# Layer 1 attention over heads: fp32 stacks of 24 rows in four partition blocks instead of bf16 stacks of 104 rows

### Which function is being tuned?

```python
x = x + attn0(layernorm(x)) + tree0(layernorm(x))   # layer 1, over all 1024 tokens of the sequence
x = x + attn1(layernorm(x)) + experts(layernorm(x)) # layer 2

def attn0(x):
    qkv = (x @ W_qkv + b_qkv).reshape(B, S, 16, 48)
    q, k, v = qkv[..., :16], qkv[..., 16:32], qkv[..., 32:]
    scores = einsum('bshd,bsgd->bshg', q, k) / 4    # heads against heads, inside one token
    attn = softmax(scores, axis=-1)
    return einsum('bshg,bsgd->bshd', attn, v).reshape(B, S, 256) @ W_out + b_out
```

### Which lines change?

Queries and keys stay fp32 and go to DRAM as they are. The stacks have, in each of four blocks of 32 partitions, 16 rows of one quarter of the tokens and 8 mask rows; a buffer holds a pair of tiles, and there are three. The mask rows are built once by GpSimd (`own_q`, `own_k`) and copied into the buffers by VectorE, where DMAs through DRAM laid them before. The store follows `qk0` directly in the sync engine's queue, and the loads of a pair, eight DMAs, take the place in the order that the split had. TensorE goes over four row blocks in turn, each into a bank of its own, in part ALONE, and over two in turn otherwise.

```diff
-ROWS_0 = ROWS + TG
-MX = GT * MAXR
+ROWS_0 = DK + TG
+QUAD = H * UT
+MX = Q4 * MAXR
+WIDE, NARROW = 4, 2
...
-    order += [("split0", 0, u) for u in sides] * even + [("low0", 0, j) for j in tiles] * odd
+    order += [("stack0", 0, chunk)] * even + [("low0", 0, j) for j in tiles] * odd
...
+ALONE_SET = frozenset(ALONE)
+
+
+def at_once(kind, n):
+
+    j = n // Q4
+    return WIDE if all((kind, 0, Q4 * j + c) in ALONE_SET for c in range(Q4)) else NARROW
...
-        KS0, QS0 = [take([CH, Q4, H, UT], BF16)], [take([CH, Q4, H, UT], BF16)]
-        XF0 = [take([CH, Q4, KD, UT]) for _ in range(2)]
-        parts0 = [take([CH, Q4, 3, KD, UT], BF16) for _ in range(2)]
+        KS0, QS0 = ([take([CH, QUAD]) for _ in range(3)] for _ in range(2))
+        XF0 = [take([Q4, CH, KD, UT]) for _ in range(2)]
...
+        def group(stack_, n, b):
+
+            j, c = divmod(n, Q4)
+            rows_ = stack_[buffer0(j)][32 * c:32 * c + ROWS_0, j % CH, :]
+            return rows_.rearrange("p (n b) -> p b n", b=Q4)[:, b, :]
...
-                if kind == "split0":
+                if kind == "qk0":
                     ch, side = divmod(n, 2)
-                    sp.wait_ge(s["split_ready"], n + 1)
-                    sp.dma_start(scr_qk0[ch, side].rearrange("j c a d h b t -> (d h) (j c a) (b t)"),
-                                 parts0[side].rearrange("p j c a b t -> p (j c a) (b t)")).then_inc(s[("partsq_stored", "partsk_stored")[side]], 16)
+                    sp.wait_ge(s["qk_whole"], n + 1)
+                    sp.dma_start(scr_qk0[ch, side].rearrange("c j d h b t -> (d h) (c j) (b t)"),
+                                 XF0[side].rearrange("p c j b t -> p (c j) (b t)")).then_inc(s[("q0_stored", "k0_stored")[side]], 16)
...
-                    ch, j = divmod(n, CH)
-                    buf = buffer0(n)
-                    sp.wait_ge(s["partsq_stored"], 16 * (ch + 1))
-                    sp.wait_ge(s["partsk_stored"], 16 * (ch + 1))
-                    if ch == 1:
-                        sp.wait_ge(s["low_done"], 2)
-                    elif ch > 1:
-                        sp.wait_ge(s["e0_scored"], Q4 * (LAST_IN_PLACE[n] + 1))
-                    for dst, side in ((KS0[buf], 1), (QS0[buf], 0)):
-                        part = lambda p, k: scr_qk0[ch, side, j, :, p:p + k].rearrange("c a d h b t -> (a d) c (h b t)")
-                        load_runs(dst[:, j, :, :, :].rearrange("p c h t -> p c (h t)"), side == 1, part, stack_0[n])
-                    if n == 0:
-                        sp.wait_ge(s["own_loaded"], 2 * 16)
-                        copy_rows(1, s["rows_copied1"])
-                    elif n == 1:
-                        sp.wait_ge(s["low_done"], 2)
-                        for to in range(CH, 2 * CH):
-                            copy_rows(to, s["rows_copied2"])
+                    buf = n % 3
+                    sp.wait_ge(s["own_rows"], 2 * (buf + 1))
+                    if n >= 3:
+                        sp.wait_ge(s["e0_scored"], Q4 * CH * (n - 2))
+                    for side, stack_ in ((0, QS0), (1, KS0)):
+                        sp.wait_ge(s[("q0_stored", "k0_stored")[side]], 16 * (n + 1))
+                        for c in range(Q4):
+                            sp.dma_start(stack_[buf][32 * c:32 * c + DK, :, :],
+                                         scr_qk0[n, side, c].rearrange("j d h b t -> d j (h b t)")).then_inc(stack_0[n], 16)
...
+            step.did(G.memset(own_q[:, :, :], 0.0))
+            for c in range(Q4):
+
+                step.did(G.affine_select(out=own_q[:, :, :], in_=own_q[:, :, :], compare_op=ALU.not_equal, fill=1.0,
+                                         base=-(32 * c + DK), pattern=[[-1, TG], [0, Q4]], channel_multiplier=1))
+            G.tensor_scalar(own_k[:, :, :], own_q[:, :, :], -NEG, NEG, ALU.mult, ALU.add).then_inc(s["own_ready"], 1)
...
+            def own_rows(buf):
+                for stack_, own in ((QS0, own_q), (KS0, own_k)):
+                    to = stack_[buf].rearrange("p j (h t) -> p (j h) t", h=H)
+                    V.tensor_copy(to, own[:, :, :].rearrange("p t b -> p (t b)").unsqueeze(1).to_broadcast([P, CH * H, UT])).then_inc(s["own_rows"], 1)
+
+            dve.wait_ge(s["own_ready"], 1)
+            own_rows(0)
...
-                elif kind == "split0":
-
-                    side = n % 2
-                    dve.wait_ge(s["qk_evac"], n + 1)
-                    to = [parts0[side][:, :, :, PART_AT[side][p], :, :].rearrange("p j c k t -> p (j c) (k t)") for p in range(3)]
-                    whole = XF0[side].rearrange("p j c k t -> p (j c) (k t)")
-                    step.did(V.tensor_tensor(whole, whole, to[0], ALU.subtract))
-                    step.did(V.tensor_copy(to[1], whole))
-                    V.tensor_tensor(to[2], whole, to[1], ALU.subtract).then_inc(s["split_ready"], 1)
+                elif kind == "qk0" and n == 1:
+                    own_rows(1)
+                    own_rows(2)
...
-                    act.wait_ge(s["qk_whole"], n + 1)
-                    A.copy(parts0[side][:, :, :, PART_AT[side][0], :, :].rearrange("p j c k t -> p (j c) (k t)"),
-                           XF0[side].rearrange("p j c k t -> p (j c) (k t)")).then_inc(s["qk_evac"], 1)
...
-                    if n % Q4 == 0:
-                        pe.wait_ge(stack_0[n // Q4], 16 * STACK_DMAS)
-                        rows_of = n // Q4
-                        if rows_of == 0:
-                            pe.wait_ge(s["own_loaded"], 2 * 16)
-                        elif rows_of == 1:
-                            pe.wait_ge(s["rows_copied1"], 2 * 16)
-                        elif rows_of == CH:
-                            pe.wait_ge(s["rows_copied2"], 4 * 16)
-                    for c in range(Q4):
-                        last = M.matmul(PS[:, BANK[event], c * P:(c + 1) * P], quad_columns(QS0, ROWS_0, n, c),
-                                        quad_columns(KS0, ROWS_0, n, c), start=True, stop=True)
-                    last.then_inc(s["m0_scored"], 1)
+                    m = at_once(kind, n)
+                    if n % m:
+                        continue
+                    if n % (CH * Q4) == 0:
+                        pe.wait_ge(stack_0[n // (CH * Q4)], 16 * STACK_DMAS)
+                    for u in range(n + 1, n + m):
+                        for sem, count in bank_reads((kind, 0, u)):
+                            pe.wait_ge(sem, count)
+                    for b in range(Q4):
+                        for u in range(n, n + m):
+                            last = M.matmul(PS[:, BANK[kind, 0, u], b * P:(b + 1) * P], group(QS0, u, b), group(KS0, u, b),
+                                            start=True, stop=True)
+                            if b == Q4 - 1:
+                                last.then_inc(s["m0_scored"], 1)
...
-                    j, b = divmod(n, Q4)
-                    if b == 0:
-                        pe.wait_ge(s["nr0_ready"], j + 1)
+                    m = at_once(kind, n)
+                    if n % m:
+                        continue
+                    if n % Q4 == 0:
+                        pe.wait_ge(s["nr0_ready"], n // Q4 + 1)
                     if n == 0:
                         pe.wait_ge(s["pick_ready"], 1)
-                    for c in range(Q4):
-                        to = PS[:, BANK[event], c * P:(c + 1) * P]
-                        M.matmul(to, quad_columns(KS0, ROWS_0, n, c), quad_columns(QS0, ROWS_0, n, c), start=True, stop=False)
-                        last = M.matmul(to, pick[:, Q4 * c + b:Q4 * c + b + 1].to_broadcast([P, P]), nrT[j % 2], start=False, stop=True)
-                    last.then_inc(s["e0_scored"], 1)
+                    for u in range(n + 1, n + m):
+                        for sem, count in bank_reads((kind, 0, u)):
+                            pe.wait_ge(sem, count)
+                    for b in range(Q4):
+                        for u in range(n, n + m):
+                            c = u % Q4
+                            to, of_c = PS[:, BANK[kind, 0, u], b * P:(b + 1) * P], slice(32 * c, 32 * c + MX)
+                            M.matmul(to, group(KS0, u, b), group(QS0, u, b), start=True, stop=False)
+                            last = M.matmul(to, pick[of_c, c, b:b + 1].to_broadcast([MX, P]), nrT[n // Q4 % 2][of_c, :],
+                                            start=False, stop=True)
+                            if b == Q4 - 1:
+                                last.then_inc(s["e0_scored"], 1)
```

More of the change, by code:

```diff
@@ L150, in slot @@
     of("clow0", i - 2)
-    if i + 1 >= TB - CH:
-        of("stack0", i + 1)
     of("vg0", i + 1)
@@ L165, in slot @@
     of("vload0", i + 1)
-    if CH <= i + CH < TB - CH:
-        of("stack0", i + CH)
     return order
@@ L248, in orders @@
     alone = enter(first) + [("weights0", 0, 0)] + low(first) + [("weights0", 0, 1)]
```

(64 more changed lines are left out.)

### What does the profiler show before the change?

How to read it: one execution, slowest core, us unless ns; L and a number is a source line. 1 busy time by engine, 2 the same in 40 slices (tenths; PEclk the granted TensorE clock), 3 DMA queues, 4 the chain that set the end, 5 groups by cost and what they waited for, 6 DMA issues and landing times.

```text
span 371.3 us, 6230 instructions; the slowest of 8 cores (362.1 to 371.3 us)
## 1 busy us (share of the span) xinstructions
PE 295.6 (80%) x2276; PEld 225.0 (61%) x2276; DVE 218.5 (59%) x465; ACT 171.7 (46%) x324; POOL 117.2 (32%) x207
## 2 busy tenths in 40 slices
PE   1274195398589629999999999999988989898995
PEld 0263195397488629878887888966655444444355
DVE  2363075278368516385467698579775768676023
ACT  3151055364537515155464366434234657575760
POOL 4052316105262652446266653434450000000000
PEclk9995589586879868899999999999999999999898
DMA  7648769896882998504355525991004800000001
GB/s 134 134 89 193 188 105 139 195 205 113 180 148 38 166 188 205 89 4 104 85 131 123 127 86 169 193 280 58 0 0 94 181 2 2 2 2 0 2 2 57
DMA packets 81408, 39.09 MB, mean 105 GB/s; under 512 B 58037, under 2 KB 76090, under 8 KB 80994
## 3 DMA queue, kind: packets, MB, share of 16 engines
q1 hardware_dynamic: 78850, 34.99, 45.4%
q10 hardware_dynamic: 2304, 3.67, 4.3%
q0 software_dynamic: 224, 0.03, 0.2%
HBM read 29.32 MB, written 9.22 MB: 104 GB/s over the span
## 4 chain that ended last, share of the span: by engine, by line
PE 50%; DMA 14%; DVE 13%; SPq 10%; issue 7%; ACT 6%; ACTq 1%
PE PS L1133 25%; DMA scr_qk<-piece 7%; PE PS L1337 5%; PE PS L1295 4%; PE PS L1319 4%; DMA piece<-scr_qk 3%; DVE nmp L908 3%; PE PS L1191 2%; SPq L556 2%; SPq L530 2%; DVE piece L738 2%; DMA scr_c<-piece 1%; SPq L549 1%; PE PS L1210 1%; DMA piece<-scr_c 1%
## 5 line engine op out<-in xcount | busy, mean ns | idle before, releaser
L1133 PE MATMUL PS<-xb,piece 128*128 128x512 f32 (+1 forms) x336 | 81.5, 391 | 8.7 <-DVE xb L738 8.1
L1133 PEld LDWEIGHTS PS<-xb,piece 128*128 128x128 f32 x336 | 59.4, 207 | 18.9 <-DVE xb L738 8.5
L908 DVE TENSOR_REDUCE nmp<-PS 128x1 f32<-128x512 f32 (+1 forms) x96 | 53.4, 596 | 26.1 <-PE PS L1298 23.8
L1104 ACT ACTIVATE piece<-PS 128x1024 f32<-128x1024 f32 (+3 forms) x64 | 42.4, 705 | 17.0 <-PE PS L1322 8.6
L1133 PE MATMUL PS<-piece,piece 128*128 128x512 f32 (+1 forms) x216 | 45.7, 356 | 0.0
L1191 PE MATMUL PS<-piece,piece 104*128 104x128 bf16 x128 | 16.8, 297 | 33.4 <-DMA piece<-scr_qk 23.7
L837 DVE TENSOR_REDUCE nm<-PS 128x4 f32<-128x512 f32 x32 | 20.0, 684 | 36.9 <-PE PS L1191 36.9
L725 POOL TENSOR_TENSOR piece<-piece,piece 128x512 fp32r<-128x512 f32 x20 | 30.1, 1505 | 32.9 <-ACT piece L1070 32.9
L1133 PEld LDWEIGHTS PS<-piece,piece 128*128 128x128 f32 x216 | 35.2, 197 | 4.7
L1191 PEld LDWEIGHTS PS<-piece,piece 104*128 104x128 bf16 x128 | 14.1, 121 | 35.0 <-issue 23.6
L1295 PE MATMUL PS<-piece,piece 103*128 103x512 bf16 (+1 forms) x96 | 31.0, 349 | 1.7 <-DVE nmp L908 1.5
(11 more groups left out here) (158 smaller groups left out, 522.7 us busy)
## 6 DMA issues: line engine op xcount, KB each, us to landing
scr_qk<-piece SPq DMA_DIRECT2D x8, 384.0 KB, 7.8
piece<-scr_qk SPq DMA_DIRECT2D x16, 192.0 KB, 3.8
piece<-in_w_gate SPq DMA_DIRECT2D x10, 256.0 KB, 3.7
piece<-in_w_up SPq DMA_DIRECT2D x10, 256.0 KB, 4.0
piece<-in_w_down SPq DMA_DIRECT2D x10, 256.0 KB, 5.1
piece<-scr_qk SPq DMA_DIRECT2D x16, 128.0 KB, 3.7
piece<-scr_v SPq DMA_DIRECT2D x8, 256.0 KB, 3.7
piece<-scr_cmb ACTq DMA_DIRECT2D x8, 256.0 KB, 4.7
```

The lines of the kernel that those rows point to most:

```text
L908: V.tensor_reduce(nmp[:, hh, i, part:part + 1], PS[:, BANK[event], 0:a_width(i, part)], AX.X, ALU.max).then_inc(s["a_maxed"], 1)
L1104: A.activation(PT[n % 2][:, 2 * p:2 * p + 2, 0:w], PS[:, 2 * p:2 * p + 2, 0:w], ACT.Exp, scale=SCALE).then_inc(s["p_ready"], 1)
L1133: last = M.matmul(to, left(a, k), right(z, k), start=start and n == 0, stop=stop and n + 1 == len(passes))
```

### How fast was the old version?

| what | value |
|---|---|
| time, median of 3 runs (lowest, highest) | 372.65 us (371.36, 395.51) |
| profiled execution, slowest core (fastest) | 371.3 us (362.1) |
| granted clock of TensorE, mean by core | 0.908 to 0.925 |
| TensorE busy, whole span | 295.6 us (80%) |
| VectorE, ScalarE busy | 218.5 us, 171.7 us |
| DMA packets, of them under 512 B | 81408, 58037 |
| store of query or key parts: number, size, median to landing | 8, 384 KB, 7.8 us |
| one stack load: queue's time to issue, median | 0.43 us |
| share of the chain: store of the parts, loads of the stacks | 7%, 3% |

### Did it help?

Run time went down by 2.5%.

The changed kernel takes 363.32 us (median of 4 runs, 362.78 to 364.66) against 372.96 us before in the same runs: a ratio of 0.9745, with a 95% interval of 0.970 to 0.979. That is 9.6 us less where 22 us less had been forecast. The profiled execution spans 361.6 us on its slowest core, and 347.8 us on its fastest.

What follows compares the result with a forecast made beforehand. The prediction took layer 1's pairs of tiles to be bound by waits for queries and keys through DRAM. First pair 7 us earlier, second, third and fourth 6 each, 3 given back: minus 22 us, so 350 us, range 338 to 366.

Steps and rivals of the forecast that it cites:

- The start of the first pair: Layer 1's first pair of tiles, waiting for queries and keys to go through DRAM: forecast to start 7 us earlier.
- The second pair: Layer 1's second pair of tiles, waiting for queries and keys through DRAM: forecast 6 us earlier.
- The third and fourth pair: Layer 1's later pairs: 6 us earlier each, from 7 us of store hidden or halved, less later maxima and issues.
- 3 us are given back where TensorE fills up behind: TensorE's work behind the pairs' waits: 3 us of the gain forecast to be lost where that engine fills up.
- the price of the products: Layer 1's products on TensorE: 16 fp32 ones about 1 us in fours, 1.8 us in twos; gain 1 to 2 us a tile.
- The strongest case against: TensorE's row groups do not overlap: 16 products take 3.5 us, about 25 us more, 18 us of waits return: 380 us.

### Why was the prediction wrong, and in which step?

The main cause of the measured outcome: about 29 us were won before TensorE's queue filled up, since queries, keys and mask rows no longer hold it up, and about 20 us of these were given back in the stretch behind, where TensorE is nearly full, mostly because the fp32 products of queries with keys (24 rows each) read their operands with a stride of 16 bytes and go only in twos there. (In fours and in twos: one after another over four or two blocks of partitions; a step is one product in each of them.) With nothing changed but these products in twos reading bf16, the kernel took 350.85 us (ratio to the kernel before 0.9385, against 0.9745 for the change); with all 24-row products reading neighbouring fp32 columns, 350.55 us (0.939).

- The start of the first pair: forecast 7 us earlier, measured 16.9 us. The store did fall from 12.13 to 3.64 us, but not mainly for its size and its packets, as argued. The mask rows' own DMAs, whose removal the prediction named and gave no time, were most of it: with these alone taken off the queues of the kernel before, the same store of 384 KB took 5.36 us, the first maxima started 7.3 us earlier, and the kernel took 366.8 us against 373.5. The weight loads behind them had been late, too: the last left the queue at 25.1 us before and at 10.7 without them. The rest goes with the split that is gone and the smaller store; no run separates these two.
- The second pair: forecast 6 us, measured 6.5 (23.4 less 16.9). With the store put back behind the wait for the context this pair started 6.2 us later, 2.3 of them lost at the first pair already, and the whole took 368.9 us. So about 4 of the 6.5 us are the early store's.
- The third and fourth pair: forecast 6 us each, measured 1.6 and 3.8. Hiding the store did not make the pair shorter by the store, since the chain of waits then ran over the context's store and load (5.98 and 3.92 us) before the third pair, and over TensorE itself before the fourth (busy for 27.5 of 30 us). What had been second in line took its place.
- These misses cancel, which is luck: 25 us were forecast up to here, 28.8 us measured.
- The step that failed is "3 us are given back where TensorE fills up behind". It was 19.9 us, between the products of exponentials with values (context products) of tiles 5 and 7. The reason lies in the price of the products: 16 were put at about 1 us in fours and 1.8 us in twos, with TensorE gaining 1 to 2 us a tile; measured were 2.26 us and 4.36 us, and 2.06 us for the 16 bf16 ones before. The price had been carried over from the context products in four column groups, whose operands lie side by side. The new ones read every fourth fp32 number. With neighbouring columns 16 in fours took 1.17 us, so the forecast price in fours was about right for a layout that the change does not have.
- In the full stretch each such microsecond counts. The maxima of tile 7 cost 4.36 us against 2.1 us with bf16 operands, the exponentials 5.6 against 2.6 us a tile, twice: 8.3 us. With bf16 in the products in twos the kernel gave back 6.4 us and not 19.9, so 13.5 us less. The other 5 us go with the clock: between 115 and 180 us the median core was granted 0.82 in the changed kernel and 0.92 with bf16 in twos, which is 6.5 us of full speed by estimate (0.10 of 65 us). A part of this follows the slow products: six products of 512 columns right behind the exponentials took 2.77 to 2.93 us in the longest case of each core, about the time at half clock, on seven of the eight cores in the changed kernel, and at most 1.67 us on every core with all 24-row products in bf16, with those in twos in bf16, and with neighbouring columns. A fall to half clock near 116 us does not: with all of them in bf16 most cores still had 9 to 20 us of it. Why the clock falls there is open.
- The 6.4 us that are given back even with bf16 in twos were not foreseen either. In that stretch TensorE was then idle for 3.5 us where it had been for 0.5 before, and its granted clock was 0.89 and not 0.96, which is 3.2 us by estimate (0.07 of 46 us).
- The strongest case against, that row groups do not overlap, did not come about. With one row block at a time a product took 0.55 us, so 4 took the 2.2 us that 8 take in twos and 16 in fours, and the kernel took more than 413 us. The forecast feared a lack of overlap, and the loss came from the time of one product instead.
- The direction and the place of the gain were right; the time fell within the range of 338 to 366 us, near its upper end, but that is luck, as one term was off by 17 us and the range covered it. The gain was 44% of the one forecast (9.6 of 22 us). The one core that was spared the long half-clock stretch took 347.8 us.

### What carries over to other kernels?

A duration may be borrowed from another matmul only if operand type, shape and also the step between the elements that it reads are the same; look at the innermost stride of both operands before pricing. Ask of a gain on a waiting chain where it ends: time that arrives at a stretch where the engine is already full is kept only if the new work is no dearer there. And small-packet DMAs at the head of a queue can cost more than their own time: taking 1,300 of 81,400 packets off moved the first maxima 7.3 us, since the transfers behind them had started late and taken longer.

### What did the runs show of the hardware that had not been expected?

- fp32 products of 24 rows by 128 columns with operands at a stride of 16 bytes took 0.55 us a step, in twos the same at a granted clock of 0.99 and of 0.50; with neighbouring columns the same step took 0.28 us at full clock and 0.50 us at half. The stride hides the clock. bf16 operands at the same 16-byte stride took 0.26 us a step, at half clock too (8 products in 1.05 us at 126 us, granted clock 0.50). bf16 operands at a stride of 8 bytes, 104 rows, took 0.13 us a product in the kernel before, at 1.00 and at 0.50.
- Products in different row blocks, each into a PSUM bank of its own, overlapped fully: 4 in one block, 8 in twos and 16 in fours took the same 2.2 us.
- The store of 384 KB took 12.13 us behind the DMAs of the mask rows and 5.36 us without them.
- A VectorE multiplication of 128x256 fp32 that took 0.43 us elsewhere took 3.03 us beside a GpSimd subtraction of 3.44 us, and TensorE waited 3.19 us behind it. In the kernel before it took 3.71 and 3.38 us on the two cores where it fell beside such a subtraction.
- Cores that execute the same program side by side got different clocks in the same stretch (0.59 to 0.93 between 115 and 140 us), and this went with spans of 347.8 to 361.6 us.
